# A GNN/MoE megakernel on one core: the expert stage of layers one and three reads and writes its rows by a table of places, the records move over 29 steps, and the batch statistics are taken as the values appear

### Which function is being tuned?

```python
def _L1_gnn_ref(...):                       # a GCN of three convolutions; A is the normalised adjacency
    x = _bn_relu(_gcn_conv(node_feat, W1, b1, s, d, norm, n), g1, be1)   # 256 -> 512
    x = _bn_relu(_gcn_conv(x, W2, b2, s, d, norm, n), g2, be2)           # 512 -> 512
    x = _gcn_conv(x, W3, b3, s, d, norm, n)                              # 512 -> 256
    return x
def _bn_relu(x, g, be):                     # mean and variance of each feature over all nodes
    mu = jnp.mean(x, axis=0); var = jnp.mean(jnp.square(x - mu), axis=0)
    return relu((x - mu) * rsqrt(var + BN_EPS) * g + be)

def _L1_ffn_ref(x, ...):                    # layer three: the same with gelu and a mask for the weights
    topk_vals, topk_idx = jax.lax.top_k(gate_logits, 2)       # 8 experts, two of them for each node
    topk_w = softmax(topk_vals)
    h = relu(einsum('td,edh->teh', x, W1) + b1)               # 256 -> 512 -> 256 in each expert
    y = einsum('teh,ehd->ted', h, W2) + b2
    return einsum('ted,te->td', y, combine)
```

### Which lines change?

1. **Experts of layers one and three.** `send_tokens` is replaced by `token_places`, which makes a table: for each of the 64 tiles of 128 places, which row of `XN` belongs there (`held`) and which row of the reply table it answers (`target`). The table comes from one-hot products: DVE writes for each of the 50 (tile, choice) columns a 125x128 one-hot and a 125x128 pair of one-hot and scaled one-hot, TensorE sums the 50 products. Beside it SP stores `XN` to HBM (`normed`), split into 112 and 13 partitions. In `unit_experts` POOL gathers the two tiles of a unit from `normed`, three units ahead, and scatters its two tiles of answers to `replies`; SP keeps the weights only. Empty places gather row 0 and write to spare rows. `take_replies` then loads the replies with plain DMAs, five groups of two choices, 112 partitions on SP and 13 on ACT, and DVE adds them as before; the stores of the output in layer three are split in the same way.
2. **Records.** `MSTEPS = (NCH - 1) * (NBLK // KS) - 1 = 29` takes the place of 35 in all four streams, so the last tiles wait for step 28.
3. **Batch statistics.** The 40 `bn_stats` behind `feature_linear` move into its block, each behind the ACT instruction that writes its values. Those behind the second convolution move into the two halves' `scaled_take`, seven chunks wide, each one chunk behind. `batch_stats` keeps the rest.

```diff
-DSTEPS = NCH * (NBLK // KS)
+MSTEPS = (NCH - 1) * (NBLK // KS) - 1
...
-    send_tokens(nc, m, K)
-    unit_experts(nc, m, l)
-    take_answers(nc, m, l, K)
+    if K == 1:
+        send_tokens(nc, m, K)
+        unit_experts(nc, m, l)
+        take_answers(nc, m, l, K)
+    else:
+        token_places(nc, m, XN)
+        unit_experts(nc, m, l)
+        take_replies(nc, m, l)
...
+def token_places(nc, m, XN):
...
+                sp.dma_start(rows[0:EVEN], held[0:EVEN]).then_inc(kept, 16)
+                sp.dma_start(rows[EVEN:B], held[EVEN:B]).then_inc(kept, 16)
...
+                for q0 in range(0, Q, TU):
+                    n = slice(q0, q0 + TU)
+                    wide = lambda ap, w: ap[:, n].unsqueeze(2).broadcast_to([B, TU, w])
+                    v.tensor_tensor(low[:, n, :], m.cst[:B, C_IOTA:C_IOTA + P].unsqueeze(1).broadcast_to([B, TU, P]),
+                                    wide(lo, P), ALU.is_equal)
+                    link(v.tensor_tensor(high[:, n, 0:TILES],
+                                         m.cst[:B, C_IOTA:C_IOTA + TILES].unsqueeze(1).broadcast_to([B, TU, TILES]),
+                                         wide(hi, TILES), ALU.is_equal))
+                    v.tensor_tensor(high[:, n, TILES:2 * TILES], high[:, n, 0:TILES], wide(s, TILES),
+                                    ALU.mult).then_inc(hot, 1)
...
+                for q in range(Q):
+                    if q % TU == 0:
+                        pe.wait_ge(hot, q // TU + 1)
+                    mm = pe.matmul(ps[:, 0:2 * TILES], low[:, q, :], high[:, q, :], start=(q == 0), stop=(q == Q - 1))
...
+def take_replies(nc, m, l):
...
+        def fetch(eng, g, p0, p1):
+            for k in range(2):
+                here = m.replies[k * NODES + g * TU * B:k * NODES + (g + 1) * TU * B, :]
+                eng.dma_start(m.bufb[p0:p1, (k * NBLK + g * TU) * D:(k * NBLK + (g + 1) * TU) * D].rearrange(
+                    "p (t w) -> p t w", w=D), here.rearrange("(t p) w -> p t w", p=B)[p0:p1]).then_inc(arrived[g], 16)
...
             def _(sp):
                 def load_unit(u):
                     k, e = u % NS, expert_of(sp, u)
-                    sp.dma_start(xin[k], rows_of(m.tokens, u)).then_inc(rows_in[k], 16)
+                    if l == 0:
+                        sp.dma_start(xin[k], rows_of(m.tokens, u)).then_inc(rows_in[k], 16)
...
+                    for u in range(NS):
+                        gather(u)
+                    for u in range(U):
+                        if u + NS < U:
+                            pool.wait_ge(turned, u + 1)
+                            gather(u + NS)
+                        pool.wait_ge(y_out, (u + 1) * TT)
+                        for t in range(TT):
+                            pool.indirect_dma_start(
+                                out=m.replies,
+                                out_offset=bass.IndirectOffsetOnAxis(ap=m.target[:, u * TT + t:u * TT + t + 1], axis=0),
+                                in_=y[u % 2][:, t, :], in_offset=None).then_inc(stored[u % 2], 16)
+                    for k in range(2):
+                        pool.wait_ge(stored[k], 16 * TT * ((U - k + 1) // 2))
...
-def scaled_take(m, out, bias=None):
+def scaled_take(m, out, bias=None, stats=None):
...
+            def count(c):
+                v.wait_ge(biased, c + 1)
+                for q in range(2):
+                    v.bn_stats(stats[:, q, c, :], out(q)[:, c * CC:c * CC + chunk_width(c)])
...
+                if bias is not None and c:
+                    count(c - 1)
+            if bias is not None:
+                count(NCH - 1)
...
+            @block.vector
+            def _(v):
+                for ch in range(2 * CH):
+                    t0, tn = HALVES[ch % 2]
+                    for f in range(4):
+                        at = f * NODES + (ch // 2 * TU + t0) * B
+                        v.wait_ge(lifted, 8 + 4 * ch + f + 1)
+                        v.bn_stats(stats[:, f, ch, :], dst[:, at:at + tn * B])
```

More of the change, by code:

```diff
@@ L184, in build @@
     m.units = sb("units", [1, UNITS[1]], I32)
+    m.place = [m.small[:B, 264 + 32 * k:264 + 32 * k + NBLK] for k in range(2)]
+    m.held, m.target = (m.small[:, at:at + TILES].bitcast(I32) for at in (328, 392))
+    m.normed = nc.dram_tensor("normed", (NODES, D), F32, kind="Internal").ap()
+    m.replies = nc.dram_tensor("replies", (2 * NODES + SPARE, D), F32, kind="Internal").ap()
     m.ldram = nc.dram_tensor("edges", (P * NT1 + SC, PF), F32, kind="Internal").ap()
@@ new lines, in take_replies, with store, _ @@
+def take_replies(nc, m, l):
+    place = lambda t, k: m.bufb[:B, (k * NBLK + t) * D:(k * NBLK + t + 1) * D]
+    with nc.cleanup_on_exit():
+        arrived = [m.sem(f"arrived{g}") for g in range(CH)]
+        first_added, second_added, stored = (m.sem(n) for n in ("first_added", "second_added", "stored"))
+        def fetch(eng, g, p0, p1):
+            for k in range(2):
+                here = m.replies[k * NODES + g * TU * B:k * NODES + (g + 1) * TU * B, :]
+                eng.dma_start(m.bufb[p0:p1, (k * NBLK + g * TU) * D:(k * NBLK + (g + 1) * TU) * D].rearrange(
+                    "p (t w) -> p t w", w=D), here.rearrange("(t p) w -> p t w", p=B)[p0:p1]).then_inc(arrived[g], 16)
+        def store(eng, g, p0, p1):
+            out = m.out.rearrange("(t p) w -> p t w", p=B)
+            x = m.X[:, :].rearrange("p (t w) -> p t w", w=D)
+            eng.wait_ge(second_added, g + 1)
+            eng.dma_start(out[p0:p1, g * TU:(g + 1) * TU, :], x[p0:p1, g * TU:(g + 1) * TU, :]).then_inc(stored, 16)
+        with nc.Block() as block:
+            @block.sync
+            def _(sp):
+                for g in range(CH):
+                    fetch(sp, g, 0, EVEN)
+                if l == 3:
+                    for g in range(CH):
+                        store(sp, g, 0, EVEN)
+                    sp.wait_ge(stored, 2 * 16 * CH)
+            @block.scalar
+            def _(act):
+                for g in range(CH):
+                    fetch(act, g, EVEN, B)
+                if l == 3:
+                    for g in range(CH):
+                        store(act, g, EVEN, B)
+            @block.vector
+            def _(v):
+                for g in range(CH):
+                    v.wait_ge(arrived[g], 4 * 16)
+                    for k in range(2):
+                        for t in range(g * TU, (g + 1) * TU):
+                            x = m.X[:, t * D:(t + 1) * D]
+                            add = v.scalar_tensor_tensor(x, place(t, k), m.weight[k][:, t:t + 1], x, ALU.mult, ALU.add)
+                        if k == 0:
+                            add.then_inc(first_added, 1)
+                            v.wait_ge(first_added, g + 1)
+                        else:
+                            add.then_inc(second_added, 1)
@@ L1467, in unit_experts @@
     NS = 2 if l == 0 else 3
+    arrivals = 16 if l == 0 else 16 * TT
     with nc.cleanup_on_exit():
@@ L1900, in _ @@
                         here = out(q)[:, c * CC:c * CC + w]
-                        act.activation(here, here, ACT.Identity, bias=bias[:, q:q + 1])
+                        o = act.activation(here, here, ACT.Identity, bias=bias[:, q:q + 1])
+                    o.then_inc(biased, 1)
     return program
@@ L2195, in _ @@
                 c = Chain(v, steps)
-                for ch in range(2 * CH):
-                    t0, tn = HALVES[ch % 2]
-                    at = (ch // 2) * TU * B + t0 * B
-                    for f in range(4):
-                        last = v.bn_stats(st[:, f, ch, :], HT(f)[:, at:at + tn * B])
-                c.link(last)
                 for f in range(4):
```

92 lines of the change are left out of this document (74 added, 18 removed).

### What does the profiler show before the change?

One profiled execution on the slowest core, in us unless ns is written; L12 is line 12 of the kernel. 1 busy time (PEld: TensorE's weight loads), 2 busy tenths in 40 slices (PEclk: granted clock), 3 DMA queues, 4 the chain that ended last, 5 costly groups with the idle time before them and its releaser, 6 DMA issues. The chain is left out here.

```text
span 7373.5 us, 69458 instructions
## 1 busy us (share of the span) xinstructions
PE 5076.5 (69%) x19887; PEld 3410.9 (46%) x19888; DVE 3016.3 (41%) x6732; ACT 1132.2 (15%) x2471; POOL 2034.6 (28%) x2121
## 2 busy tenths in 40 slices
PE   0510899959567688989893939976699945538285
PEld 0410454435445244444773825545567744436264
DVE  9910897753511301000202148777621142257501
ACT  0000540000011003000201313330133311110021
POOL 1877000000011230333232037770000047720202
PEclk9999999979879799999896969988789965568597
DMA  3000324427322330433332637765300047746054
GB/s 102 3 3 3 120 119 158 137 95 242 104 84 92 111 115 34 155 130 128 108 115 96 216 95 213 211 169 180 117 17 12 5 130 211 211 141 220 28 200 159
DMA packets 485504, 882.67 MB, mean 120 GB/s; under 512 B 89716, under 2 KB 382672, under 8 KB 482416
## 3 DMA queue, kind: packets, MB, share of 16 engines
q1 hardware_dynamic: 393408, 676.71, 26.6%
q0 software_dynamic: 91824, 202.62, 10.3%
HBM read 625.89 MB, written 253.24 MB: 119 GB/s over the span
## 5 line engine op out<-in xcount | busy, mean ns | idle before, releaser
L1852 PE MATMUL acc<-bufa,bufb 125*128 125x500 f32 (+1 forms) x3060 | 1202.2, 540 | 54.7 <-DMA bufa<-by_src 43.9
L807 POOL DMA_INDIRECT bufa<-tablea,list x832 | 788.1, 947 | 1335.7 <-DVEq L2535 1005.6
L1852 PEld LDWEIGHTS acc<-bufa,bufb 125*128 125x128 f32 x3060 | 541.9, 192 | 601.6 <-issue 544.3
L266 POOL DMA_INDIRECT edges_sorted<-list,slots x448 | 434.9, 971 | 1026.6 <-PE acc L1852 444.2
L371 POOL DMA_INDIRECT edges<-scratch,slots x391 | 461.4, 1180 | 280.7 <-DVE scratch L469 153.8
L2838 PE MATMUL ps<-scratch,bufa 128*125 128x264 f32 x1664 | 421.5, 418 | 155.7 <-DVE bufa L832 85.1
L2838 PEld LDWEIGHTS ps<-scratch,bufa 128*125 128x125 f32 x1664 | 337.3, 205 | 239.5 <-issue 171.0
L1592 DVE TENSOR_TENSOR bufb<-psy,bufb 128x256 f32<-128x256 f32 x160 | 67.9, 424 | 884.4 <-PE psy L1547 884.4
L1547 PE MATMUL psy<-bufb,bufa 128*128 128x256 f32 x1536 | 350.7, 384 | 19.4 <-ACT bufa L1567 19.0
L1397 POOL DMA_INDIRECT bufb<-answers,small x125 | 129.5, 1036 | 840.6 <-PEq L1392 528.3
L1536 PE MATMUL psh<-bufa,bufb 128*128 128x256 f32 (+1 forms) x1280 | 349.3, 428 | 15.3 <-DMA bufb<-in_L_ffn_b 15.3
(11 more groups left out here) (524 smaller groups left out, 7999.8 us busy)
## 6 DMA issues: line engine op xcount, KB each, us to landing
bufa<-by_src SPq DMA_DIRECT2D x100, 1250.0 KB, 5.6
passed<-bufa SPq DMA_DIRECT2D x208, 512.0 KB, 4.0
bufa<-passed SPq DMA_DIRECT2D x208, 512.0 KB, 4.3
bufa<-by_dst SPq DMA_DIRECT2D x60, 1250.0 KB, 9.3
bufb<-in_L_ffn_W SPq DMA_DIRECT2D x128, 512.0 KB, 4.5
by_dst<-bufa SPq DMA_DIRECT2D x50, 812.5 KB, 3.4
by_src<-bufa POOLq DMA_DIRECT2D x30, 1250.0 KB, 6.7
slot<-by_src SPq DMA_DIRECT2D x20, 1250.0 KB, 5.7
```

The source lines that it names most:

```text
L266: pool.indirect_dma_start(out=m.lsorted, out_offset=bass.IndirectOffsetOnAxis(ap=m.slots[:, c:c + 1], axis=0), in_=m.list[:, c * PF:(c + 1 ...
L807: pool.indirect_dma_start(out=rows(t % RT), out_offset=None, in_=table, in_offset=bass.IndirectOffsetOnAxis(ap=lst[:, t, 0:1].bitcast(I32) ...
L1852: mm = pe.matmul(acc[c % 2][q][:, 0:w], x(k)[:, q * P:(q + 1) * P], ring.of(s)[:B, kk, 0:w], start=(k == 0), stop=(k == NBLK - 1))
```

### How long did it take before?

| what | us |
|---|---|
| time, median of 3 runs (7374.7 to 7378.09) | 7375.98 |
| the profiled execution: its own time | 7375.3 |
| the profiled execution: its span | 7373.5 |
| TensorE busy | 5076.5 (69%) |
| VectorE busy | 3016.3 (41%) |
| GpSimd busy | 2034.6 (28%) |
| the 448 scatters of records (L266), mean 0.971 each | 434.9 |
| the 125 gathers of answers (L1397), mean 1.036 each | 129.5 |
| the 125 scatters of tokens (L1379), mean 0.961 each | 120.1 |

### What was predicted before the run?

Blocks paid by their last engine: POOL's exposed indirect DMAs and gaps, DVE alone in batch_stats. Terms -74.0 - 30.6 - 92 + 12.4 - 42.6 - 45.7 = -272.5 against the span 7373.5 gave 7101.0, median 7103.5 (say 7104); range 7080 to 7160.

### Faster or slower?

The kernel now needs 3.7% less time.

| | before | after |
|---|---|---|
| median, us (8 runs each, side by side) | 7375.3 | 7112.0 |
| lowest to highest | 7369.2 to 7383.3 | 7088.9 to 7114.5 |
| span of the profiled execution | 7373.5 | 7110.3 |

The ratio is 0.9634, with an interval of 0.9623 to 0.9645 (the two medians alone give 0.9643, inside it): faster by 3.6 to 3.7%. The median lies 8 us above the forecast of 7104 and inside its range. The forecast's own case came about: POOL does not pace the units, the silence behind the streams is gone, and the split transfers run fast. Within that case one term was too large (the replies) and one too careful (the silence behind the experts' block).

The account below looks back on a forecast made before the run.

Parts of the forecast that it names:

- The forecast's own case: Whole kernel: the terms come about as summed, 7103.5 us, say 7104; chance 0.82.
- What bounds the kernel: Row of blocks, each paid by its last engine: POOL's exposed indirect DMAs, gaps behind its scatters, DVE alone in batch_stats.
- Records, -74: Four streams over 29 steps: DVE, not POOL, ends them; first stream -18.9, dense_rows -19.4, halves -17.9 each.
- Batch statistics, -30.6: Two batch_stats blocks: 15.5 us of DVE-only work each goes, hidden behind the first product and in the halves.
- The table, -46 each: token_places in layers one and three: 24 us with the barrier takes the place of 69.9 us, -92 together.
- slow short passes: token_places: if 128 columns cost more than half of 256, TensorE sets the pace, up to 28 us, 8 more each.
- The experts' block, +6.2 each: unit_experts: units stay at 7.88 us, the end pays two scatters and an 8.0 us POOL gap; +12.4 together.
- The replies, -42.6 and -45.7: take_replies: 6.4 MB at 318 GB/s, 27.3 us instead of 69.9 in layer one, 33.7 instead of 79.4 in layer three.
- (a): Expert units: POOL's four indirect DMAs pace them, 9.9 us a unit, 128 us more, 7232; chance 0.07.
- (b): Expert units: the same POOL pacing eats the whole gain, 4.25 us a unit, slower than before; chance 0.03.
- (c): Streams' ends: the 11 us gap belongs to the block's end, not POOL's last scatter; 7148; chance 0.05.
- (d): Token store, replies, last store: split transfers run like 125 partitions, +7 each, +35 each, +3; 7191; chance 0.02.

Follow-up runs that it names:

- the stream of 128: Second stream of the kernel before with its 448 record scatters shared out as 120, 128, 144 and 56; silences 2.6, 4.3, 5.0 and 6.6 us, total time not given.
- the blocks with added gathers: Expert blocks of the changed kernel with gathers of 32-byte rows added, two more a unit in layer one, four in layer three; 7194.7 us, +83.
- eight indirect DMAs a unit: Layer three of the changed kernel with four more gathers of 32-byte rows a unit there, two more in layer one; units there 10.12 us, whole kernel 7194.7 us.
- six: Layer one of that same kernel with added gathers, two more a unit there; units stay at 7.88 us, whole kernel 7194.7 us.
- the records alone: Kernel before with only the record scatters spread over 29 steps instead of 35; 7299.7 us, ratio 0.9901.
- the step numbers: Changed kernel with 35, 33, 31 and 32 steps for first stream, first half, second half and dense_rows in place of 29; 7135 us, one run.

### Why the prediction held, step by step

- **What bounds the kernel.** Held: each of the three parts brought about its own term, and they add up.
- **Records, -74.** Measured -19.0, -17.4, -17.5 and -19.4 at the four ends: -73. From the end of DVE's last take to the next block the first half needs 3.3 us, where I had 2.6. (The 3215.6 in the prediction should be 3215.8 by its own rows.)
- **Batch statistics, -30.6.** -16.0 behind the first product, -15.5 behind the second: -31.5. The four instructions behind the last chunk take 1.63 us (I had 1.6), beside ACT.
- **The table, -46 each.** 22.8 us where I had 24: -47.1 and -47.5 against the blocks of 69.9 and 70.2 us. DVE sets it. Ten passes of 128 columns took 1.38 us, within 1.1 to 2, so the bound of slow short passes was not needed. The store of the rows moved 302 GB/s (3833 to 3841) and stayed under DVE's cover.
- **The experts' block, +6.2 each.** +3.1 and +4.0. The steady state came out to the hundredth (7.88). The end was mis-sized: the silence I took as 8.0 us by a line through 50 and 112 scatters was 4.4. The line lacks that, for scatters of records, the silence starts anew behind every 113th: the stream of 128 paid for 15, 3.7 us to the next block's first instruction. The experts' block has 128 indirect DMAs too, but half of them are gathers; that the restart explains its 4.4 is likely and not shown, since 0.8 us are left over and the blocks with added gathers do not follow.
- **The replies, -42.6 and -45.7.** This is the term that was mis-sized: 33.2 and 40.2 us where I had 27.3 and 33.7, so -36.7 and -39.2. I took the rate of a store of the same rows and the same split, 318 GB/s; the loads move 247 and 240. The lower bound, 204 GB/s, was kept for the range and would have given 38.6 in layer one. The share of the DMA engines I expected, near 1, was right: what was wrong was to carry GB/s at full share from one transfer to another. The stores moved 318, loads of weights and tokens 403, and these loads 238 to 258, all at a share near 1; why is open.
- **Sum.** The terms as measured: -73.3 - 31.5 - 94.6 + 7.1 - 75.9 = -268.2, against -272.5 predicted. Between the two profiled executions lie -263.2; the other 5.0 us stand in stretches that the change does not touch, and the changed kernel's runs spread over 25 us. The sum is off by less than the replies' 12.4 us because the experts' blocks (5.3), the table (2.6) and the statistics (0.9) came out better than forecast: that the total is so close is partly luck.
- **Rivals.** (a) and (b) decide where they were said to: at eight indirect DMAs a unit POOL paces them, at six not. (c) is ruled out by the records alone and by the step numbers. (d) names a real price, some 80 us, that the split avoids.

### What carries over to other kernels?

Work on an idle engine's queue can move into a block that another engine bounds as long as the sum of its own times stays under that engine's period; six indirect DMAs of 1.25 us under 7.88 us left the units as they were, eight cost all of the excess. What stands at the block's end is paid all the same: 9 us for the six. Cover the end of a scattering engine with the last steps of another one, and move by how many steps its own end lies late. A full DMA share does not tell the GB/s: take a transfer's rate from a row as like it as can be had, and keep a wide range where there is none. Split a transfer whose partitions leave most of the DMA engines idle: here it was 104 to 121 GB/s for 125 partitions and 240 to 247 for 112 and 13.

### What was not expected of the hardware?

POOL's cost of indirect DMAs does not end with the last of them. Behind scatters of records, counted from the start of the block or from the pause ahead of the 114th, the silence until the next block's first instruction was 2.6 us for 7, 3.7 for 15, 5.0 for 31, 5.3 for 40, 6.6 for 56, 8.3 for 72, 11.1 for 111 and 11.2 to 11.6 for 112; behind scatters of tokens it was 5.1 for 25 and 7.0 to 7.2 for 50. The prediction says that the profile does not show what the silence consists of, but the rows of POOL's queue name most of it. The DRAIN begins 1.3 us behind the last scatter of records and takes 0.62, 1.28, 2.58, 3.31, 4.62, 5.93, 9.11 and 9.20 us in these eight, which is 0.05 us and 0.082 for each scatter; behind it come 0.7 us to the next block. What the DRAIN waits for stays open. It is not packets in flight: in the kernel before, the DMA share is 0.00 from 2750.0 to 2759.5.

The pause took 3.0 to 6.0 us in the streams and 0.2 us in the experts' block, where POOL has time to spare. Blocks that mix gathers with scatters do not fit the line: the DRAIN behind the experts' 128 takes 2.01 us, and with the added gathers of 32-byte rows it takes 7.73 behind 192 and 5.28 behind 256 (silences of 10.8 and 8.4 us), and no pause can be picked out there.
